# Value projection by seven products of quarters, placed behind query projections, in a fused attention and feed-forward kernel

## What was changed

Scores were x·(x·Wk^T)^T; now the query side is multiplied by Wk first (q = x·Wk, stored to DRAM `q` and read back, split, as `XQ`), and the transposed plain input `XT` serves as the keys. All four blocks of queries are projected first. Then the values are computed from the last token block to the first, in eight turns `v`, each with seven products of quarters that have four contraction chunks each. Sums of quarters of x are made by `s_sums`, stored to `ss` and read back; sums of quarters of Wv by `t_sums`, which serves the feed-forward units as well. Each turn's results are put together on VectorE from PSUM (`vu2`, `vu3`, `v_sum`) and split; the values of token blocks 3 and 2 go through DRAM `vs`. Eight weight units are split in the first two stages, four of them in turns with the query chunks 11, 10, 9 and 8, and the loads of `wc` for the first feed-forward stage move from chunks 12, 11, 10, 9, 7 and 6 to chunks 7, 6 and 5 for five of the seven. The diff, cut:

```diff
 def tensor_program(te):
...
-        for ss in range(2, 16):
-            kind, h, tt = proj(ss)
-            for cc in range(NCH):
...
-                for j in range(4):
-                    if cc == 0:
-                        te.wait_ge(v_p, 4 * (ss - 2) + j + 1)
...
-                    mm = triple(PS[(ss % 2) * 4 + j], a, b, cc == 0, cc == NCH - 1)
+        for t in range(1, 4):
+            x = XT[t]
+            for j in range(8):
+                te.wait_ge(a_q, 8 * (t - 1) + j + 1)
+                for i, cc in enumerate(CC):
+                    if j == 0 and i % 2 == 0:
+                        te.wait_ge(v_x, x_done(4 * t + i // 2))
+                    mm = triple(PS[j], wq_at(i, j), (x[0][:, cc, :], x[1][:, cc, :]), i == 0, i == 7)
+                mm.then_inc(pe_p, 1)
+        def product_v(v, k):
+            t, u = v_block(v), v % 2
+            what, w = PRODV[k]
+            ps, turn = vbank(v, k), vturn(v, k)
+            if k == 2:
+                te.wait_ge(av_u1, v + 1)
+            elif k == 3:
+                te.wait_ge(vv_c[22], v + 1)
+            elif turn < 8:
+                te.wait_ge(a_q, 24 + turn + 1)
+            else:
+                v_read(te.wait_ge, turn - 8)
...
+            for p in range(4):
+                a = operand(t, p, what)
+                mm = triple(ps, (a[0][:, c], a[1][:, c]), (WY[w][:, 0, p, :], WY[w][:, 1, p, :]),
+                            p == 0 and k not in (2, 3), p == 3, k in (2, 3))
+            mm.then_inc(pe_v[k], 1)
+        for v in range(8):
+            for k in ORDER_V:                      # (1, 6, 7, 5, 2, 4, 3)
+                product_v(v, k)
...
 def scores(blocks):
...
-                                (K[g][0][:, dc, 0:w], K[g][1][:, dc, 0:w]), dc == 0, dc == NCH - 1)
+                                (XT[g][0][:, dc, 0:w], XT[g][1][:, dc, 0:w]), dc == 0, dc == NCH - 1)
 def vector_program(ve):
...
+        def t_sums(k):
+            ve.wait_ge(a_w, k + 1)
+            ve.wait_ge(v_wp, k + 1)
+            b11, b21, b22, b12 = (pieces(k)[:, i, :] for i in range(4))
+            ve.tensor_tensor(b11, b12, b11, op=ALU.subtract).then_inc(v_step, 1)
+            ve.tensor_tensor(b12, b22, b12, op=ALU.subtract).then_inc(v_step, 1)
...
+            step(ve.tensor_tensor(b22, b22, b11, op=ALU.subtract))
+            ve.tensor_tensor(b21, b21, b22, op=ALU.subtract).then_inc(v_ts, 1)
+        def s_sums(i):
...                                                # the same on four 128x256 quarters of x
+        def v_sum(v, c):
+            k = {22: 5, 21: 4, 12: 3}[c]
...
+            ve.wait_ge(pe_v[k], v + 1)
+            ve.wait_ge(vv_u[3], v + 1)
+            add_v(QOUT[o], QSN[1 if c == 12 else 2], vbank(v, k), vv_c[c])
...
+        for v in range(8):
+            k = ku(3 + v) if v < 5 else None
+            if v > 0:
+                low_v(v - 1, 12)
+            if k is not None:
+                low_plain(k)
+                t_sums(k)
+            vu2(v)
+            vu3(v)
+            if k is not None:
+                low_sums(k)
+            v_sum(v, 22)
+            low_v(v, 22)
...
+            low_v(v, 11)
...
+            v_sum(v, 21)
+            low_v(v, 21)
+            v_sum(v, 12)
+        low_v(7, 12)
...
+                    if q in UNIT_A:                # {11: 8, 10: 9, 9: 10, 8: 11}, among the softmax steps
+                        low_plain(ku(UNIT_A[q]))
+                        t_sums(ku(UNIT_A[q]))
+                if i == 1 and q in UNIT_A:
+                    low_sums(ku(UNIT_A[q]))
 def scalar_program(sc):
...
+        def high_v(v, c):
+            m = 4 * v + TIMES_V.index(c)           # TIMES_V = (22, 11, 21, 12)
+            if 4 <= m < 16:
+                sc.wait_ge(st_v[m % 2], 16 * (m // 2))
...
+            sc.copy(v_into(m)[0], src).then_inc(a_p, 1)
```

More of the change, by code:

```diff
@@ new lines, in build_program, with slots, two @@
+    XS1 = at("XS1", [128, 4096], F32, oE + 16 * KB).rearrange("p (s w) -> p s w", w=512)
+    def slots(name, offs):
+        return [at(f"{name}{m}", [128, 4096], BF16, o).rearrange("p (h c w) -> p h c w", h=2, w=512)
+                for m, o in enumerate(offs)]
+    WQ = [[at(f"WQ{i}{n}", [128, 1024], BF16, (oD + i * 4 * KB if i < 6 else oB + i * 4 * KB) + e * 2 * KB)
+           for e, n in enumerate("HL")] for i in range(NCH)]
+    def two(name, off):
+        return at(name, [128, 8192], BF16, off).rearrange("p (m h c w) -> p m h c w", m=2, h=2, w=512)
@@ L203, in add, with quarters, unit_of @@
         CH.extend(items)
-    def unit(u):
-        d, p = (fk_d, fr_d, fv_d)[u // 4], u % 4
-        add(f"u{u}", [("w", d[c * 128:(c + 1) * 128, h * 512:(h + 1) * 512], u) for c in (p, p + 4) for h in range(2)])
+    def quarters(d, p):
+        return [d[c * 128:(c + 1) * 128, h * 512:(h + 1) * 512] for c, h in ((p, 0), (p + 4, 0), (p + 4, 1), (p, 1))]
+    def unit_of(u):
+        return quarters((fk_d, fr_d, fv_d)[u // 4], u % 4)
     def mixed(x):
@@ L212, in mixed, with ring_place @@
                       for e, c in enumerate((p + 4, p))])
[L214 to L228, removed]
+    add("xq3", [xs(q_d, 3, cc, XQ[3]) for cc in range(NCH)])
+    add("xq0", [xs(q_d, 0, cc, XQ[0]) for cc in range(NCH)])
+    add("xq2", [xs(q_d, 2, cc, XQ[2]) for cc in range(NCH)])
+    add("xq1a", [xs(q_d, 1, cc, XQ[1]) for cc in range(4)])
+    add("xq1b", [xs(q_d, 1, cc, XQ[1]) for cc in range(4, 8)])
     for x in range(32):
         mixed(x)
-    PLACE, NTH, OLD, last = [], [], [], {}
+    def ring_place(n):
+        return n % NST if n < N["m0"][0] else (n - N["m0"][0]) % 4
+    PLACE, NTH, OLD, last, times = [], [], [], {}, {}
     for n in range(len(CH)):
-        i = n % NST if n < N["m0"][0] else (n - N["m0"][0]) % 4
+        i = ring_place(n)
         PLACE.append(i)
         OLD.append(last.get(i))
-        NTH.append(1 if OLD[n] is None else NTH[OLD[n]] + 1)
         last[i] = n
+        times[i] = times.get(i, 0) + 1
+        NTH.append(times[i])
     def landed(wait, n):
@@ new lines, in four_landed, with pieces, x_at, x_done @@
+    def four_landed(wait, f):
+        n = FOURS.index(f)
+        wait(ld_f[n % 2], 64 * (n // 2) if n > 1 else 64)
+    def pieces(k):
+        kind, u = WU[k]
+        if kind == "u" and u >= EARLY:
+            return WS[u % 2]
+        return FOUR[FOURS.index(WU[k]) % 2]
+    def x_at(i):
+        if i // 4 == 1:
+            return XS1[:, i % 4 * 2:i % 4 * 2 + 2, :]
+        n = FOURS.index(("x", i // 2 * 2))
+        return FOUR[n % 2][:, i % 2 * 2:i % 2 * 2 + 2, :]
+    def x_done(i):
+        return i + 5
@@ new lines, in plain_parts, with sums_parts @@
+    def plain_parts(k):
+        kind, p = WU[k]
+        if kind == "wv":
+            return [((0, 2), WY01[:, :, 0, p, :], WY01[:, :, 1, p, :]),
+                    ((2, 3), WY[2][:, 0, p, :], WY[2][:, 1, p, :])]
+        h, l = UO_P[uo_at(p)]
+        return [((0, 3), h, l)]
+    def sums_parts(k):
+        kind, p = WU[k]
+        if kind == "wv":
+            return [((0, 2), WY36[:, :, 0, p, :], WY36[:, :, 1, p, :]),
+                    ((2, 4), WY45[:, :, 0, p, :], WY45[:, :, 1, p, :])]
+        h, l = UO_T[uo_at(p)]
+        return [((0, 4), h, l)]
@@ new lines, in span, with k_sem, v_block, operand @@
+    def span(src, ab):
+        return src[:, ab[0], :] if ab[1] - ab[0] == 1 else src[:, ab[0]:ab[1], :]
+    WPOS = (0, 1, 2, 3, 5, 6, 4)
+    def k_sem(n):
+        return n if n < 2 else n // 2 + 1
+    def v_block(v):
+        return 3 - v // 2
+    PRODV = {1: ("11", 0), 2: ("12", 1), 3: (2, 2), 4: ("22", 6), 5: (3, 3), 6: (0, 4), 7: (1, 5)}
+    ORDER_V = (1, 6, 7, 5, 2, 4, 3)
+    GROUP = {1: 0, 2: 0, 6: 1, 7: 2, 5: 3, 3: 3, 4: 4}
+    TIMES_V = (22, 11, 21, 12)
+    def operand(t, p, what):
+        if what == "11":
+            return tuple(x[:, p, 0:256] for x in XT[t])
+        if what == "12":
+            return tuple(x[:, p + 4, 0:256] for x in XT[t])
+        if what == "22":
+            return tuple(x[:, p + 4, 256:512] for x in XT[t])
+        return tuple(s[:, what, :] for s in SB[t % 2][p])
@@ new lines, in vturn, with vbank, v_read, v_into @@
+    def vturn(v, k):
+        return 5 * v + GROUP[k]
+    def vbank(v, k):
+        return PS[vturn(v, k) % 8]
+    def v_read(wait, turn):
+        v, g = turn // 5, turn % 5
+        if g == 0:
+            wait(v_p, 4 * v + 2)
+        elif g < 3:
+            wait(vv_u[g + 1], v + 1)
+        else:
+            wait(vv_c[{3: 12, 4: 21}[g]], v + 1)
+    def v_into(m):
+        v, c = m // 4, TIMES_V[m % 4]
+        i, j, u, t = c // 10 - 1, c % 10 - 1, v % 2, v_block(v)
+        if t > 1:
+            b = HL[m % 4]
+            return b[:, 0, :], b[:, 1, :]
+        w = slice(j * 512, (j + 1) * 512)
+        return tuple(x[:, 2 * i + u, w] for x in V[t])
@@ L263, in G, with q_out @@
+    def q_out(n):
+        return QFIRST[n] if n < 8 else QOUT[1 + n % 2]
     def G(q):
@@ L414, in sync_program, with load_pieces @@
     def sync_program(sy):
```

(282 more changed lines are left out.)

494 lines of the change are left out of this document (278 added, 216 removed).

## What the kernel has to compute

```python
# per core: x is [2048, 1024] float32, W is [2048, 1024]
kv = x @ W.T
K, V = kv[:, :1024], kv[:, 1024:]
scores = x @ K.T + causal_mask            # -inf above the diagonal
x1 = layernorm(x + (x + softmax(scores) @ V))
xp = x1 shifted down by one row (first row zero)
xr, xk = mu_r * x1 + (1 - mu_r) * xp, mu_k * x1 + (1 - mu_k) * xp
r = sigmoid(xr @ W_r.T)
k = square(relu(xk @ W_k.T))
y = layernorm(x1 + (x1 + r * (k @ W_v.T)))
```

## The kernel as it stood

| what | value |
|---|---|
| median of 3 runs | 1155.95 us |
| profiled execution, its own time | 1155.7 us |
| its span on the slowest core | 1154.1 us |
| TensorE matmul (PE) busy | 1141.4 us, 99%, 6143 instructions |
| VectorE (DVE) busy | 609.5 us, 53% |
| ScalarE (ACT) busy | 447.9 us, 39% |
| GpSimd (POOL) busy | 279.7 us, 24% |
| chain that ended last | PE 91%, POOL 3%, DVE 2%, DMA 2% |

### One profiled run, no edit

One profiled execution on the slowest core, in us unless ns is written; L12 is line 12 of the kernel. 1 busy time (PEld: TensorE's weight loads), 2 busy tenths in 40 slices (PEclk: granted clock), 3 DMA queues, 4 the chain that ended last, 5 costly groups with the idle time before them and its releaser, 6 DMA issues.

```text
span 1154.1 us, 18363 instructions; the slowest of 8 cores (1151.5 to 1154.1 us)
## 1 busy us (share of the span) xinstructions
PE 1141.4 (99%) x6143; PEld 599.4 (52%) x6143; DVE 609.5 (53%) x907; ACT 447.9 (39%) x737; POOL 279.7 (24%) x354
## 2 busy tenths in 40 slices
PE   9999999999999999999999999999999999999996
PEld 3444444444444455454454557888874444444442
DVE  4556455642353233454323467776666665576864
ACT  4444233331232021222211334666564452346664
POOL 0000000000000011122111235532333334279882
PEclk9999999999999999999999999999999999999998
DMA  7555366662253161476656665776446654677662
GB/s 186 152 169 186 89 200 201 201 174 101 77 162 96 21 114 57 118 176 157 148 121 170 178 183 152 226 210 195 139 130 184 190 175 127 176 226 216 241 222 89
DMA packets 141932, 182.77 MB, mean 158 GB/s; under 512 B 44048, under 2 KB 95504, under 8 KB 141840
## 3 DMA queue, kind: packets, MB, share of 16 engines
q1 hardware_dynamic: 134512, 155.92, 47.3%
q0 software_dynamic: 7328, 25.69, 7.5%
HBM read 108.18 MB, written 64.49 MB: 150 GB/s over the span
## 4 chain that ended last, share of the span: by engine, by line
PE 91%; POOL 3%; DVE 2%; DMA 2%; issue 1%; ACT 0%; DVEq 0%; POOLq 0%; SPq 0%; ACTq 0%
PE ps L736 25%; PE ps L737 25%; PE ps L738 25%; PE ps L904 3%; PE ps L903 3%; PE ps L905 3%; PE ps L906 3%; PE ps L902 3%; PE ps L907 3%; DMA TP<-ka 1%; PE ps L825 1%; POOL X L684 1%; POOL SU L669 1%; POOL SU L670 1%; DMA STG<-x 0%
## 5 line engine op out<-in xcount | busy, mean ns | idle before, releaser
L669 POOL TENSOR_TENSOR SU<-TP 128x256 f32<-128x256 f32 x48 | 42.5, 885 | 181.2 <-DVE TP L1084 135.9
L1143 DVE TENSOR_TENSOR OUT<-SN,ps 128x512 f32<-128x512 f32 x94 | 64.0, 681 | 35.8 <-PE ps L738 34.7
L637 POOL DMA_DIRECT2D Z<-xtok x16 | 8.9, 555 | 289.2 <-PE ps L738 288.3
L1143 DVE TENSOR_TENSOR SN<-SN,ps 128x512 f32<-128x512 f32 x72 | 49.2, 683 | 36.6 <-PE ps L738 35.7
L706 POOL DMA_DIRECT2D x1t<-XTS x32 | 24.5, 767 | 173.7 <-ACT XTS L1349 172.9
L1333 ACT ACTIVATE PROB<-ps,NEGM 128x512 f32<-128x512 f32 (+3 forms) x36 | 22.6, 633 | 102.8 <-DVE NEGM L1036 102.8
L1349 ACT COPY XTS<-ps 128x512 f32<-128x512 f32 x32 | 18.4, 585 | 111.4 <-PE ps L825 111.4
L1068 DVE SCALAR_TENSOR_TENSOR Z<-ps,RZ,Z 128x512 f32<-128x512 f32 x16 | 12.0, 749 | 73.8 <-PE ps L907 71.7
L1455 ACT ACTIVATE OUT<-OUT 128x512 f32<-128x512 f32 x32 | 20.1, 628 | 62.7 <-DVE OUT L1143 62.7
L670 POOL TENSOR_TENSOR SU<-TP 128x256 f32<-128x256 f32 x48 | 42.1, 877 | 6.9
L684 POOL TENSOR_TENSOR X<-X,RR 128x512 f32<-128x512 f32 x30 | 40.8, 1373 | 11.1 <-DVE RR L1185 11.0
(11 more groups left out here) (449 smaller groups left out, 3502.4 us busy)
## 6 DMA issues: line engine op xcount, KB each, us to landing
STG<-x1t SPq DMA_DIRECT2D x64, 256.5 KB, 5.0
STG<-x SPq DMA_DIRECT2D x56, 256.0 KB, 5.5
WA<-wc SPq DMA_DIRECT2D x28, 512.0 KB, 6.9
Z<-xtok POOLq DMA_DIRECT2D x16, 512.0 KB, 4.7
x<-Z POOLq DMA_DIRECT2D x16, 512.0 KB, 4.9
x1t<-XTS POOLq DMA_DIRECT2D x32, 256.0 KB, 2.8
ka<-OUT SPq DMA_DIRECT2D x32, 256.0 KB, 3.3
r<-OUT SPq DMA_DIRECT2D x32, 256.0 KB, 3.0
```

The costliest lines, as they stand in the source:

```text
L669: step(gp.tensor_tensor(s1, a21, a22, op=ALU.add))
L1143: ve.tensor_tensor(out, a, ps, op=ALU.add).then_inc(count, 1)
```

## A guess before measuring

The prediction took TensorE, through its number of matmuls, to bound the kernel: 1155.95 us less 20.7 us for 96 fewer matmuls plus 2 us for waits gives about 1137 us, range 1134 to 1146 us.

## Measured

Change in run time: +5.4%.

The changed kernel takes 1216.55 us (median of 4 runs, 1214.22 to 1227.18) against 1155.74 us for the kernel before: a ratio on record of 1.0538, 95% interval 1.0483 to 1.0594. The changed kernel's profiled execution took 1227.18 us, the longest of the four, with a span of 1225.5 us on core 0. Some lines of its page: busy time, then TensorE, granted clock and DMA in 40 equal slices, then the chain that ended last.

The account below looks back on a forecast made before the run.

Parts of the forecast that it names:

- The count of matmuls: Projections: 1440 matmuls (queries 768, values 672) in place of 1536; 96 fewer at 0.216 us give back 20.7 us.
- the one from busy time to pace: Value turns: VectorE's work, 13 of 18 us in the first five turns, fits beside TensorE's seven products.
- 2 us for all waits together: Waits in the value turns, the start and the return of the queries: 2 us added to the time.
- The durations that it used: VectorE in the value turns: 0.69 us per 128x512 operation, about 7 us for a weight unit with sums and lows.
- short waits there: Value turns: product 3 has about 2 us to spare, turns waiting for a DRAM spill less; only short waits expected.
- four late units of weights would hide in the attention: Attention: VectorE is busy for 59 of 168 us, so four units of about 7 us should hide.
- The way to the other side: VectorE and spills lag 2 to 3 us in eight turns, four units delay softmax: near 1160 us; slower given 0.06.

## Afterwards

### Why the prediction was wrong

The prediction was 1137 us, faster by 19 us; the kernel took 1216.55 us, slower by 61.

The count of matmuls was right. The projection lost 96 of 1536 matmuls at 0.216 us, worth 20.7 us, and all else on TensorE kept its count. In the two kernels that did not prepare the eight early weight units, but stored zeros in their place, the eight value turns took 145.0 us on every core, exactly their 672 matmuls.

The step that failed is the one from busy time to pace. The prediction counted VectorE as busy for 13 of the 18 us of a turn, took it that this fits, and added 2 us for all waits together. On the slowest core the time lost to waits and to the lower clock behind them came to 14.9 us in the queries, 63.4 us in the value turns and 13.8 us from the first score to the end: 92.1 us, against 20.7 us given back. The durations that it used were right (0.68 us for a sum, 0.69 us for a low part), and VectorE was busy for only 97.8 of the 208.4 us of the value stage. In that stage ScalarE and VectorE stood still for transfers while they had little to do, and the prediction put no time on transfers that stand in their order of work.

The main cause of the measured slowdown: the preparation of weight sets and the spills of values to DRAM stand in the same ordered work of ScalarE and VectorE as the steps that free TensorE's banks, with too few buffers or too wide a wait, so TensorE waited for DMA landings. The largest piece was turn 0: it took 55.1 us on the slowest core in place of 18.1, while ScalarE waited 11.0 and 12.1 us for the store of a weight unit to leave the one buffer of unit sums. Turns 1 to 3 lost another 26 us, with ScalarE waiting for spills. Of the 63.4 us lost in the value turns about 16 are matmuls at the lower of the two clocks behind the gaps. Three parts of it were shown by runs:

- The wait for a spill asked for more than its buffer needed. With a semaphore for each of the four buffers, and nothing else changed, the kernel took 1191.63 us: 24.9 us back. Turns 1 to 3 then ran at 18.1 us, and turn 0 still took 49.3 (core 0). The prediction saw that turns with a spill had less to spare, but expected short waits there; one spill took 16.7 us to land behind two weight stores and beside a 2 MB read-back.
- The two buffers for weight pieces worked as one, since each set's sums were split only behind the landing of the next set. With this order turned round alone, the sets came every 9.6 us in place of 12.7, TensorE reached the values at 174.5 us in place of 188.1, and the kernel took 1205.72 us: 10.8 us back. The prediction did not look at the weight sets beside the queries at all; it counted work in the turns only.
- With both edits 35.4 us came back (1181.17 us). What was left ahead of the attention was mostly turn 0 with the preparation of the eight early units: with that left out and zeros stored in their place, on top of the edits and a shift of loads that is told next, the kernel took 1148.34 us in place of 1175.65, and turn 0 ran at the pace of the others.

That four late units of weights would hide in the attention was near the truth, but another thing in the attention was missed: the loads for the feed-forward layer, moved to the last chunks, stood in front of the transpositions of the probabilities, one of which then took 16.9 us to land. From the first score to the end the kernel lost 11.4 us (824.9 against 813.5, median of the cores). With four of the loads put behind the transpositions, beside the two edits, TensorE waited there for 0 to 4.6 us on the eight cores in place of 2.4 to 14.9; the stretch took 815.2 us in place of 819.1, a difference within what kernels with the loads unmoved differ by (816.8 to 824.9 us).

The way to the other side that the prediction named, VectorE and the spills falling behind in every turn, gave 1160 us. It was near the mechanism, and the spills were part of it. The size was wrong, at 2 to 3 us a turn: single waits of TensorE in turn 0 came to 12.5 and 9.3 us. So was the place: the loss was not spread over the eight turns but sat in the first four, 37 us of it in turn 0.

What stays open: how the 27.3 us of the early units divide between the wait for the store of the unit before (13.9 us in one piece in the trace with both edits) and the traffic of their loads was not separated by a run. Nor was it shown that all 20.7 us can be had: the best kernel, which leaves the early units out, is 6.6 us faster than the kernel before (1154.95 us in the same series).

### What to carry to other kernels

Where one engine is busy all the time, a change that takes work from it is worth its count only if the engines that free its banks keep up. List, for each engine that frees its banks, what stands ahead of that step in program order, and ask of each entry which landing it waits for and how late that landing can be; the share of busy time does not answer that. Two buffers are two only if the step that frees the first does not stand behind the arrival of the second, and a semaphore that counts several buffers together can make a step wait for a younger transfer than the one that it needs, as the spills did here.

### What the runs showed of the hardware

The cores of one execution drifted apart: all run the same program, and before the change the first score came at 338.2 to 340.3 us on the eight cores, after it at 373.8 to 400.1. The 16 spills of 256 KB on one core took from 2.6 to 16.7 us to land. Whether the spread of the landings is what drove the cores apart was not tested; in the kernel without early units and with all edits the first score came at 320.8 to 326.4 us.
